# Narrow one-hots of an adjacency build: four steps in one two-tensor comparison on VectorE

## What was changed

The numbers that the narrow one-hots are compared with (`nlo`, f32, one column for each step) are copied once to f16 (`nlo16`), in two pieces as they are made. The four `tensor_scalar` comparisons of a VectorE group, each of 128 x 128, become one `tensor_tensor` comparison of 128 x 512, whose two inputs are the iota, repeated for each of four steps, and the group's four numbers, each repeated 128 times by a step of zero. The semaphore `low_dve` rises once for a group instead of once for a step. GpSimd's share and its instructions stay as they are, as do the wide one-hots.

```diff
@@ names
+        NLO16 = 2 * JA + max(NWORD, NGATE)
+        nlo16 = zT[:, NLO16:NLO16 + (JA + 1) // 2].bitcast(F16)
+        assert NLO16 + (JA + 1) // 2 <= 3 * JA
@@ counts
-            made[by_pool(g)] += len(steps_of(g))
+            made[by_pool(g)] += len(steps_of(g)) if by_pool(g) else 1
@@ expand
                     e.tensor_scalar(nlo[:, a0:a0 + n], sets[0][:, 0:n], -1.0, None, ALU.mult).then_inc(own_dve, 1)
+                    e.wait_ge(own_dve, own.up())
+                    e.tensor_copy(nlo16[:, a0:a0 + n], nlo[:, a0:a0 + n]).then_inc(own_dve, 1)
                     own.up()
@@ low_hots
-                    for j in steps_of(g):
-                        e.tensor_scalar(lo_hot[:, g % NLO, j % LG, :], minus_iota[:, :], nlo[:, j:j + 1], None,
-                                        ALU.is_equal).then_inc(low_dve, 1)
+                    j0, n = g * LG, len(steps_of(g))
+                    e.tensor_tensor(lo_hot[:, g % NLO, 0:n, :], minus_iota[:, :].unsqueeze(1).broadcast_to([P, n, P]),
+                                    nlo16[:, j0:j0 + n].unsqueeze(2).broadcast_to([P, n, P]), ALU.is_equal).then_inc(low_dve, 1)
```

## The computation

```python
edge_index = jnp.stack([src, dst])
x = _layernorm(x + _L0_gnn_ref(x, ..., src, dst))        # three GCN layers, sums over src
x = _layernorm(x + _L1_gnn_ref(x, edge_index, W, b))     # segment_sum(h[src], dst)
x = _layernorm(x + _L2_gnn_ref(x, edge_index, ...))      # GIN: segment_sum(x[src], dst), two dense layers
x = _layernorm(x + _L3_gnn_ref(x, edge_index, edge_type_8, ...))   # two relational layers, mean per relation
```

## Baseline

| what | value |
|---|---|
| time, median of 3 runs | 3381.78 us (3381.7 to 3384.83) |
| the profiled execution's own time | 3388.58 us |
| span of the profiled execution | 3386.7 us |
| busy over the span: PE / DVE / POOL / ACT | 2448.9 / 2483.4 / 1985.1 / 509.9 us |
| matmuls of the build (L464), first to last start | 99.3 to 469.7 us |
| granted TensorE clock over the span, mean | 0.949 |
| chain of waits that ended last, DVE hi_hot L1177 / DVE lo_hot L1185 | 7% / 3% of the span |

### Its profile

The page is one execution under the profiler, slowest core; times in us unless marked ns, Lnnn a source line. Parts: engine busy times, 40 slices in busy tenths (PEclk is TensorE's granted clock), DMA queues, the critical chain, the costliest instruction groups (busy, mean ns, idle before and its releaser), DMA issues.

```text
span 3386.7 us, 73088 instructions
## 1 busy us (share of the span) xinstructions
PE 2448.9 (72%) x27967; PEld 1801.3 (53%) x27967; DVE 2483.4 (73%) x6336; ACT 509.9 (15%) x989; POOL 1985.1 (59%) x2158
## 2 busy tenths in 40 slices
PE   4677778998994766666666666996666666676667
PEld 1222255557443555555555555775555555565556
DVE  5999983556416877777777777667777777777777
ACT  2455552116112000000000000550000000000003
POOL 1788840000006777777777776116777777777776
PEclk9889898998997999999999999998999999999999
DMA  1000000000011222222222221112222222222221
GB/s 42 16 1 1 1 6 2 1 1 2 1 39 48 53 54 53 54 54 54 54 54 54 54 54 45 70 76 60 54 53 54 54 53 54 53 54 54 54 54 40
DMA packets 76149, 138.75 MB, mean 41 GB/s; under 512 B 29902, under 2 KB 44640, under 8 KB 75810
## 3 DMA queue, kind: packets, MB, share of 16 engines
q0 software_dynamic: 53120, 108.90, 12.3%
q1 hardware_dynamic: 18934, 24.46, 2.1%
q10 hardware_dynamic: 3756, 0.73, 0.2%
HBM read 116.35 MB, written 17.62 MB: 40 GB/s over the span
## 4 chain that ended last, share of the span: by engine, by line
PE 32%; DMA 25%; POOL 17%; DVE 14%; issue 8%; ACT 2%; ACTq 1%; SPq 0%; DVEq 0%; POOLq 0%
DMA adj<-table,adj 25%; POOL adj L739 17%; PE banks L584 8%; DVE hi_hot L1177 7%; PE banks L516 6%; PE banks L509 3%; PE banks L587 3%; DVE lo_hot L1185 3%; PE banks L631 2%; PE banks L643 2%; PE banks L491 1%; PE banks L682 1%; PE banks L495 1%; ACT adj L822 1%; PE banks L616 1%
## 5 line engine op out<-in xcount | busy, mean ns | idle before, releaser
L584 PE MATMUL banks<-adj 128*128 128x129 f16 x13280 | 1412.9, 226 | 697.7 <-DMA adj<-table,adj 683.8
L739 POOL DMA_INDIRECT adj<-table,adj x1660 | 1574.7, 949 | 538.5 <-PE banks L584 316.2
L584 PEld LDWEIGHTS banks<-adj 128*128 128x128 f16 x13280 | 1077.1, 100 | 924.8 <-DMA adj<-table,adj 910.7
L1475 DVE TENSOR_TENSOR adj<-adj,banks 128x516 f32 x1660 | 1147.4, 691 | 460.6 <-PE banks L584 423.0
L587 PE MATMUL banks<-adj 128*128 128x127 f16 x6640 | 1248.6, 224 | 0.0
L587 PEld LDWEIGHTS banks<-adj 128*128 128x128 f16 x6640 | 672.4, 101 | 1.3 <-issue 1.0
L1459 DVE TENSOR_SCALAR adj<-adj 128x512 f16<-128x512 f16 x1660 | 642.9, 388 | 0.0
L713 POOL TENSOR_SCALAR lo_hot<-minus_iota,zT 128x128 f16<-128x128 f16 x392 | 323.5, 842 | 134.6 <-PE banks L464 72.6
L464 PE MATMUL banks<-hi_hot,lo_hot 128*128 128x400 f16 x977 | 269.6, 383 | 114.6 <-DVE hi_hot L1177 75.2
L1177 DVE TENSOR_SCALAR hi_hot<-iota,zT 128x400 f16<-128x400 f16 x977 | 271.0, 340 | 7.1 <-PE banks L464 6.7
L720 POOL MEMSET adj<- 128x1548 f16 x1 | 1.4, 1388 | 468.2 <-PE banks L516 468.2
(11 more groups left out here) (229 smaller groups left out, 1811.7 us busy)
## 6 DMA issues: line engine op xcount, KB each, us to landing
adj<-table,adj POOLq DMA_INDIRECT x1660
table<-adj SPq DMA_DIRECT2D x25, 512.0 KB, 2.6
table<-split SPq DMA_DIRECT2D x6, 256.0 KB, 2.3
out_dram<-xres SPq DMA_DIRECT2D x6, 256.0 KB
adj<-in_L_gnn_W_dram SPq DMA_DIRECT2D x1, 1024.0 KB, 7.4
adj<-in_L_gnn_W_dram SPq DMA_DIRECT2D x2, 512.0 KB, 9.1
adj<-scr_index SPq DMA_DIRECT2D x1, 830.0 KB
scr_index<-adj SPq DMA_DIRECT2D x1, 512.0 KB
```

What stands on the lines that cost most here:

```text
L584: m = e.matmul(ps[:, g * CH // 2:g * CH // 2 + b - a], hot[:, s, g * P:g * P + P], gath[:, s, a:b], start=(q == 0), stop=(q == 1), skip_gr ...
L739: e.indirect_dma_start(gath[:, s, 0:2 * D], None, table, bass.IndirectOffsetOnAxis(ap=index[:, which, j:j + 1].bitcast(U32), axis=0)).then ...
L1475: e.tensor_tensor(a, a, ps[:, :].rearrange("p (g d) -> p g d", g=G)[:, :, 0:D + 1], ALU.add).then_inc(accumulated, 1)
```

## Forecast, written ahead of the run

The prediction took VectorE to bound the adjacency build, with GpSimd the nearest next bound. It summed 22 us saved less 1 for casts less 6 given back to 15 us, so 3381.8 becomes 3366 us, range 3343 to 3391.

## Measured

The kernel needs nearly the same time, 0.2% less.

The kernel with the change takes 3375.87 us, the median of 21 runs, against 3382.28 us of the kernel before in as many runs: a ratio of 0.998 with a 95% interval of 0.9973 to 0.9987. The gain of 6.4 us is clear of the noise, and less than half of the 15 us that were forecast.

What follows compares the result with a forecast made beforehand.

Steps and rivals of the forecast that it cites:

- VectorE sets the pace of the build, and what it saves reaches the end: Adjacency build: VectorE idled only 7.1 us before wide one-hots, so its savings reach the end until another engine binds.
- The two-tensor comparison takes 1 ns an element: VectorE's new 512-element comparison: no packing of pairs, 686 ns duration, about 0.61 us when followed at once.
- the 0.34 us forecast for that case: Two-tensor comparison if pairs were packed: about 0.34 us, saving up to 60 us, of which GpSimd lets perhaps 35 through.
- The four comparisons cost 0.76 us: VectorE's four removed comparisons take 0.76 us; replacing them saves 0.15 us for each of 147 groups, 22 us.
- GpSimd gives back 6 us: GpSimd, nearest next bound in the build, has almost no slack at a 348 us stage; estimated loss 6 us.
- The two casts cost under 1 us: The two added casts: under 1 us, entered as a loss of 1 us.
- The strongest way to the other side: Two-tensor instructions slow GpSimd's comparison from 845 to 970 ns; kernel ends near 3393 us; chance of slower by over 0.2%: 0.20.

## Review

### Why the prediction was wrong

The main cause: the four short comparisons were priced with delays that GpSimd causes. With GpSimd idle, four of them cost 0.65 us and the two-tensor one that replaces them 0.60, so that a group saves 0.048 us and 147 groups save 7 us. That is shown by two kernels in which VectorE makes all narrow one-hots and GpSimd none, one with the change and one without: their builds differ by 11.5 us over 245 groups, and their times by 10.7 us. In the change as made the VectorE time spent on narrow one-hots shrank by 19.9 us, but that on wide ones grew by 11.8, as GpSimd's delays moved to them. The build became 8.2 us shorter, and the measured gain of the change is 6.4 us.

- VectorE sets the pace of the build, and what it saves reaches the end: right. It idles 7 us before its wide one-hots in both kernels, and when the two-tensor comparison alone was made faster by 39 us in sum, the build became 36 us shorter.
- The two-tensor comparison takes 1 ns an element because its second input has a step of zero, and costs 0.61 us: right. It costs 0.595 us beside GpSimd and 0.600 without it. The last of them, for 128 elements, costs 0.203 us, where 512 cost at most 0.603, which is 1.04 ns an element. With a second input of step one, in a kernel that leaves out the numbers to compare with, it costs 0.330 us; that kernel takes 3349 us where the kernel before took 3389, which bears out the 0.34 us forecast for that case.
- The four comparisons cost 0.76 us, so a group saves 0.15 and all groups 22 us: this is the step that failed. The 0.76 us were read at one place of the timeline, beside a running GpSimd comparison; the mean of the whole build was 0.73, and without GpSimd it is 0.65. The narrow part did shrink by 19.9 us (107.4 to 87.5), near the forecast. But the 12.4 us in it above the unheld price of 585 x 0.1624 us were no property of the narrow instructions. Each comparison of GpSimd costs VectorE about 0.11 us on average, on whatever VectorE runs then that can be held up; the two-tensor comparison isn't, and GpSimd's 392 comparisons stay. So the wide one-hots took the delays over and grew by 11.8 us (266.4 to 278.2). All delays together stayed nearly the same: 12.4 and 28.2 us on narrow and wide ones before, none and 41.3 after. Here the kernels without GpSimd's comparisons give the unheld prices, and what the wide ones wait longer for TensorE than there (6.4 us before, 5.0 after) is taken off. With half of GpSimd's comparisons it was 21.2 us.
- GpSimd gives back 6 us because it has little slack left: wrong in its mechanism, though a loss of such a size was there. TensorE's waits for GpSimd's one-hots fell, from 5.6 to 2.3 us, and GpSimd's own idle time stayed, 72.6 and 73.9 us. It was still 73.1 us where the faster two-tensor comparison had made the build 326 us long. What was given back was time of VectorE.
- The two casts cost under 1 us: right. They last 0.41 and 0.43 us, and the first matmul of the build started at 98.4 us, against 99.3.
- The strongest way to the other side, in which a two-tensor instruction holds GpSimd up for longer than four short ones do, until GpSimd sets the pace at 970 ns a comparison: half of it is there. By the records from 99 to 462 us, a comparison of GpSimd that overlaps a two-tensor one lasts 1071 ns on average (161 of 380), and the others 625 ns. In the kernel before, those that overlapped narrow one-hots lasted 1004 ns (221 of 380), and the others 624. But the mean of all fell from 845 to 814 ns. In the kernel before, 43 comparisons, all of them beside narrow one-hots, lasted between 1.57 and 2.60 us, 92 us together. In the changed one none lasts over 1.556 us. The other 337 of before had a mean of 680 ns, so it is the loss of the very long ones that brought the mean down:

```profile
L713 POOL TENSOR_SCALAR lo_hot<-minus_iota,zT x392: 597/622/2602, 66.5 to 461.9; 128x128 f16<-128x128 f16 x196
```

```profile
L716 POOL TENSOR_SCALAR lo_hot<-minus_iota,zT x392: 594/621/1556, 68.1 to 453.0; 128x128 f16<-128x128 f16 x196
```

The two lines are those of the kernel before and of the changed kernel, with the duration in ns as min/median/max. Why the very long ones are gone was not isolated by a run.

### What to carry to other kernels

Where two engines hinder each other, take the price of an instruction from a stretch, or a run, in which the other engine is silent, and sum the delays as a term of their own: they belong to the other engine's instructions and move to a neighbour when the delayed instruction is replaced. An f16 comparison of two tensors only beats four f16 comparisons with a per-partition number by much if both inputs have an innermost step of one (0.330 us against 0.65); with a step of zero it gains 0.05 us. Price an instruction by the distance to the next start, not by its duration: here 0.673 us of duration are 0.595 us of cost, and 0.247 are 0.162.

### What the runs showed of the hardware that was not expected

- VectorE's and GpSimd's comparisons of f16 in SBUF delay each other unevenly. A comparison of GpSimd of about 0.6 us costs VectorE about 0.11 us on average, and VectorE's wide comparisons go on while it runs: in the changed kernel 408 of the 977 begin and end within the record of one comparison of GpSimd. A two-tensor comparison of VectorE loses nothing, and a comparison of GpSimd beside it lasts 1071 ns instead of 625. That is so although, in the records, 95 of the 147 two-tensor comparisons start less than 0.3 us after a comparison of GpSimd has started.
- How long GpSimd is held up goes with the length of the two-tensor comparison: by 446 ns on average beside one that costs 0.595 us, and by about 235 ns (867 instead of 631) beside one that costs 0.330.
- The Trainium skill says in "SBUF — State Buffer", section "Who interferes with whom", that a VectorE instruction with two SBUF inputs contends with a GpSimd instruction that reads SBUF, and so does one in a mode that uses both of VectorE's port pairs, which `tensor_scalar` can enter. For the latter it says that whichever of the two engines issues first gets the shared ports for the whole instruction and the other is blocked until it ends. That both kinds of VectorE's comparison contend with a reading GpSimd agrees with these runs. A block for the length of GpSimd's whole record does not: by an estimate, 0.6 us for each of 392 comparisons would cost VectorE up to 235 us of the build, and it lost 41. By the starts and durations that the trace shows, the measurement decides, and VectorE's delay is partial. The trace does not name the mode of an instruction.
- How the 0.11 us come about (a fixed hand-over, or the length of GpSimd's own access) stays open, since GpSimd's comparison had one width in all runs.
